# Routing worked out inside the last shared turn instead of after it

### Which function is being tuned?

```python
logits = xf @ gate_w                                   # 512 -> 8 experts
top_logits, top_idx = jax.lax.top_k(logits, 2)
top_gates = jax.nn.softmax(top_logits, axis=-1)
gates = jnp.sum(jax.nn.one_hot(top_idx, E) * top_gates[..., None], axis=1)
h = gelu(jnp.einsum('nd,edh->neh', xf, w1) + b1)
out_e = jnp.einsum('neh,ehd->ned', h, w2) + b2
routed = jnp.einsum('ne,ned->nd', gates, out_e)
shared = gelu(xf @ shared_w1 + shared_b1) @ shared_w2 + shared_b2
return (routed + shared).reshape(B, S, D)
```

### What was edited?

The logits and the choice of turn b + 1 are taken in turn b, behind its second down-projection. In the last turn the ranks follow the first up-projection, and VectorE works out the positions and the first pass's comparisons between its other work; GpSimd takes two of the products. The one-hot product of the first pass stands at the end of that turn, the second pass's comparisons and product behind and among the first three steps of the tiles. The first seven gathers of the first pass, like those of the second before, come as two halves: the rows first (all but the last before the sums are stored), then the sums. For that a token's row in DRAM is laid out as two halves of 528 numbers, the first padded by zeros.

```diff
             in_turns(pool, turn)
+            pool.wait_ge(hi_step, 1)
+            place = hi_hot[:, 0:TT, 1, :]
+            nc.gpsimd.tensor_scalar(hi_hot[:, 0:TT, 0, :], place, part[:, 0:1], None, ALU.mult).then_inc(hi_step, 1)
+            pool.wait_ge(hi_step, 2)
+            nc.gpsimd.tensor_tensor(place, place, lanesb[:, 0:TT].unsqueeze(2).to_broadcast([P, TT, HALF_TILES]),
+                                    ALU.mult).then_inc(hi_step, 1)
...
             pool.wait_ge(tokens_ready, 1)
+            for m in range(AHEAD - 1):
+                gather_rows(0, m)
             pool.wait_ge(base_stored[0], 16 * B + 1)
-            for n in range(AHEAD):
-                gather(n)
+            gather_rows(0, AHEAD - 1)
+            for m in range(AHEAD):
+                gather_sums(0, m)
+            for m in range(AHEAD):
+                pool.wait_ge(c_sums[m], 16)
+                pool.sem_inc(c_base[0], 1)
+            pool.wait_ge(tokens_ready, 2)
             for n in range(TILES):
                 scatter(n)
...
# VectorE
+            def choice(b):
...
+                until(dve, lg_done, b, 1)
+                step(nc.vector.tensor_scalar(L[:, :, :], PS[:, 0, 0:NT * E_].rearrange("p (i e) -> p i e", e=E_),
+                                             wdown[:, 2:3], None, ALU.mult))
+                dve.sem_inc(lg_read[0], 1)
+                choose(b, 0, step)
+                choose(b, 1, step)
+                nc.vector.tensor_tensor(dlt[:, :], v12[:, 1, :], v12[:, 0, :], ALU.subtract).then_inc(dlt_ready[0], 1)
+                dve.sem_inc(oh_ready[0], 1)
...
+            def lo_place(k):
+                of = slice(k * TT, (k + 1) * TT)
+                nc.vector.tensor_tensor(lo_hot[k][:, :, :], lanesb[:, :].unsqueeze(1).to_broadcast([P, TT, P]),
+                                        lohi[:, 0, of].unsqueeze(2).to_broadcast([P, TT, P]),
+                                        ALU.is_equal).then_inc(lo_ready, 1)
...
                 if first:
                     columns(0)
+                    choice(0)
                     biases()
-                until(dve, lg_done, b, 1)
...
-                choose(b, 0, step)
                 lows(0)
-                choose(b, 1, step)
...
+                gates(b, step, first)
+                if last:
+                    positions()
+                    hi_place(0)
                 lows(1)
-                gates(b, step, first)
                 lows(2)
                 gate_pieces(b, step)
                 lows(3)
...
                 largest(emax[:, 2:3], row[:, WB1:WB1 + FE].bitcast(F32), AX).then_inc(e_max[0], 1)
+                if last:
+                    lo_place(0)
                 until(dve, h1_loaded, b, 16)
                 for i in range(NT):
...
+                    if i == 1 and not last:
+                        choice(b + 1)
                     if i == 2:
                         expert_scales(b, row)
+                if last:
+                    tokens(0)
+                    experts()
                 until(dve, e_high, b, 2)
...
+            until(dve, e_low, B - 1, 1)
+            lo_place(1)
             dve.wait_ge(experts_ready, 1)
...
+            def between(k):
+                if k == -1:
+                    hi_place(1)
+                if k == 0:
+                    tokens(1)
-            in_steps(dve, step)
+            in_steps(dve, step, between)
# TensorE
                     last.then_inc(up_done[0], 1)
+                    if last_turn and f == 0:
+                        ranks()
...
+                    if i == 1 and not last_turn:
+                        logits(b + 1)
+                if last_turn:
+                    place(0)
...
+            def between(k):
+                if k == 0:
+                    place(1)
+            in_steps(pe, step, between)
```

More of the change, by code:

```diff
@@ L156, in attention_phase @@
         x2 = wstage[:, 1, :].rearrange("p (r c) -> p r c", r=NT)
-        x2p = sb("x2p", [P, NT, 2, C], F16)
+        x2row = sb("x2row", [P, NT, 2 * HALF], F16)
+        x2p = x2row[:, :, 0:2 * C].rearrange("p r (a c) -> p r a c", a=2)
         ps_s1 = ps("ps_s1", [P, 2, 512], F32)
@@ L464, in _ @@
             pool.wait_ge(consts_set, 5 + G)
+            nc.gpsimd.memset(x2row[:, :, 2 * C:], 0.0).then_inc(consts_set, 1)
+            pool.wait_ge(consts_set, 6 + G)
             nc.gpsimd.memset(KS[KPARTS:P, :, :, :], MUNIT).then_inc(consts_set, 1)
-            pool.wait_ge(consts_set, 6 + G)
+            pool.wait_ge(consts_set, 7 + G)
             def prepare(hs):
@@ L1171, in ffn_phase @@
         xT = ring_all[:, 2 * NT * C:3 * NT * C].bitcast(F16).rearrange("p (k a n) -> p k a n", k=KT, a=2)
[L1172 to L1176, removed]
+        base = ring_all[:, (RING - 2) * 2 * HALF:RING * 2 * HALF].rearrange("p (i c) -> p i c", i=NT)
+        B_SECOND, B_FIRST, B_ROW = 0, 1, 2
+        past = 2 * WROW + TT * P // 2
+        lo_hot = [big[:, at:at + TT * P // 2].bitcast(BF16).rearrange("p (n m) -> p n m", m=P) for at in (0, 2 * WROW)]
+        hi_hot = big[:, past:past + 2 * TT * HALF_TILES].bitcast(BF16).rearrange("p (n a m) -> p n a m", a=2, m=HALF_TILES)
         wall = sb("f_wall", [P, 4], F32)
@@ L1289, in ffn_phase @@
         lg_read = signal("f_lg_read", 1, "dve")
-        g_step = signal("f_g_step", 20, "dve")
+        l_step = signal("f_l_step", 12, "dve")
+        g_step = signal("f_g_step", 8, "dve")
         dlt_ready = signal("f_dlt_ready", 1, "dve")
@@ L1329, in ffn_phase @@
         c_y = signal("c_y", 1, "dve")
+        c_gather = [signal("c_gather%d" % z, 16, None) for z in range(RING)]
+        c_sums = [sem("c_sums%d" % m) for m in range(AHEAD)]
         c_store = [signal("c_store%d" % z, 16, None) for z in range(RING)]
@@ L1353, in tile, with in_steps @@
             return t + z // RING, z % RING
-        def in_steps(eng, step):
+        def in_steps(eng, step, between):
             for k in (-2, -1, 0):
                 step(0, k, RING)
+                between(k)
             with eng.Fori(0, FULL) as t:
@@ L1458, in gather, with gather_rows, gather_sums @@
                     pool.wait_ge(c_store[z][0], 16 * t)
[L1459 to L1472, removed]
+                pool.sem_inc(c_base[0], 1)
+                nc.gpsimd.indirect_dma_start(
+                    out=ring[:, z, :], out_offset=None, in_=rows_dram,
+                    in_offset=bass.IndirectOffsetOnAxis(ap=from_i[:, n:n + 1], axis=0)).then_inc(c_gather[z][0], 16)
+            def gather_rows(k, m):
+                n = k * HALF_TILES + m
+                t, z = n // RING, n % RING
+                if t:
+                    pool.wait_ge(c_store[z][0], 16 * t)
+                nc.gpsimd.indirect_dma_start(
+                    out=ring[:, z, 0:HALF], out_offset=None, in_=halves_dram,
+                    in_offset=bass.IndirectOffsetOnAxis(ap=half_i[:, k, 0, m:m + 1], axis=0)).then_inc(c_gather[z][0], 16)
+            def gather_sums(k, m):
+                z = (k * HALF_TILES + m) % RING
                 nc.gpsimd.indirect_dma_start(
                     out=ring[:, z, HALF:2 * HALF], out_offset=None, in_=halves_dram,
-                    in_offset=bass.IndirectOffsetOnAxis(ap=half_i[:, 1, n - HALF_TILES:n - HALF_TILES + 1], axis=0)
-                ).then_inc(c_sums[n - HALF_TILES], 16)
+                    in_offset=bass.IndirectOffsetOnAxis(ap=half_i[:, k, 1, m:m + 1], axis=0)).then_inc(c_sums[m], 16)
             def scatter(n):
@@ L1502, in _ @@
                         pool.wait_ge(c_store[z][0], 16 * ((HALF_TILES - z + RING - 1) // RING))
-                    for m in range(n + 1, n + AHEAD):
-                        gather_sums(m)
                     for m in range(AHEAD - 1):
-                        pool.wait_ge(c_sums[m], 16)
+                        gather_sums(1, m)
+                    for m in range(AHEAD - 1):
+                        pool.wait_ge(c_sums[m], 32)
                         pool.sem_inc(c_base[0], 1)
-                if n + AHEAD < TILES:
+                if HALF_TILES <= n + AHEAD < HALF_TILES + AHEAD - 1:
+                    gather_rows(1, n + AHEAD - HALF_TILES)
+                elif n + AHEAD < TILES:
                     gather(n + AHEAD)
@@ L1590, in step @@
                     gates(*tile(t, k))
+            def between(k):
+                pass
             act.wait_ge(experts_ready, 1)
-            in_steps(act, step)
+            in_steps(act, step, between)
         @block.vector
@@ L1638, in _ @@
                                        hup[:, 0:1].unsqueeze(2).to_broadcast([P, NT, 3])))
[L1639 to L1642, removed]
+            nc.vector.tensor_tensor(ydn[:, :], hdn[:, :], wdown[:, 1:2], ALU.mult).then_inc(scaled, 1)
+            dve.wait_ge(scaled, 2)
+            dve.wait_ge(b1_loaded, 16 * 5)
             def biases():
@@ L1689, in per_expert, with step @@
                 return ap.unsqueeze(2).to_broadcast([P, NT, E_])
+            def choice(b):
+                n = [0]
```

(129 more changed lines are left out.)

66 lines of the change are left out of this document (11 added, 55 removed).

### What did one profiled run look like?

How to read it: one execution, slowest core, us unless ns; L and a number is a source line. 1 busy time by engine, 2 the same in 40 slices (tenths; PEclk the granted TensorE clock), 3 DMA queues, 4 the chain that set the end, 5 groups by cost and what they waited for, 6 DMA issues and landing times. The chain is left out here.

```text
span 1442.6 us, 29613 instructions
## 1 busy us (share of the span) xinstructions
PE 1137.3 (79%) x9888; PEld 635.6 (44%) x9937; DVE 893.2 (62%) x1843; ACT 754.8 (52%) x1212; POOL 410.6 (28%) x537
## 2 busy tenths in 40 slices
PE   3348788888888887888878741999999379997996
PEld 1224345344444443444434321444444167775774
DVE  4664465766657666576634344666666857774785
ACT  1526466465674665747635422343343057775784
POOL 4126302203122032121310202010011057665674
PEclk8568999999999999999979865999999679998998
DMA  4061430524405334153232122353353057765773
GB/s 153 29 175 39 111 104 13 180 74 106 139 19 161 103 83 132 49 154 110 67 101 71 60 103 80 118 205 126 124 201 119 31 192 242 238 196 181 233 245 119
DMA packets 84908, 179.88 MB, mean 125 GB/s; under 512 B 11505, under 2 KB 34289, under 8 KB 81780
## 3 DMA queue, kind: packets, MB, share of 16 engines
q1 hardware_dynamic: 66260, 117.84, 26.8%
q0 software_dynamic: 18592, 61.33, 13.5%
HBM read 110.57 MB, written 71.63 MB: 126 GB/s over the span
## 5 line engine op out<-in xcount | busy, mean ns | idle before, releaser
L847 DVE TENSOR_REDUCE mx<-ps_s 128x2 f32<-128x256 f32 (+3 forms) x256 | 209.8, 819 | 141.6 <-PE ps_s L1021 140.6
L649 ACT ACTIVATE pT<-ps_s,escale 128x1024 f32<-128x1024 f32 (+3 forms) x256 | 203.7, 796 | 173.7 <-PE ps_s L1052 172.7
L1019 PE MATMUL ps_s<-big 96*128 96x384 f16 (+3 forms) x512 | 138.5, 322 | 65.4 <-DVE mx L847 41.2
L1050 PE MATMUL ps_s<-big 101*128 101x256 f16 (+3 forms) x512 | 137.8, 321 | 41.4 <-DMA big<-mT 21.4
L1859 DVE COPY big<-f_ew 128x1024 int32 (+1 forms) x156 | 110.0, 706 | 35.4 <-PE f_ps L2008 19.4
L479 POOL TENSOR_TENSOR parts<-qk,parts 128x512 f16<-128x512 f32 x64 | 74.5, 1164 | 200.4 <-ACT parts L609 200.2
L2008 PE MATMUL f_ps<-f_xgT,big 128*128 128x128 f16 x1872 | 121.6, 223 | 6.0 <-ACT f_xgT L1560 6.0
L2020 PE MATMUL f_ps<-big,f_gp 128*128 128x512 f16 x468 | 115.2, 382 | 0.7 <-DVE f_gp L1865 0.7
L2008 PEld LDWEIGHTS f_ps<-f_xgT,big 128*128 128x128 f16 x1872 | 112.0, 100 | 6.5 <-issue 6.1
L1019 PEld LDWEIGHTS ps_s<-big 96*128 96x128 f16 x512 | 51.8, 102 | 139.4 <-DVE mx L847 74.5
L1466 POOL DMA_INDIRECT f_ring<-token_rows,f_from_i x72 | 86.2, 1198 | 88.7 <-DVE f_to_i L1849 45.7
(11 more groups left out here) (301 smaller groups left out, 2093.6 us busy)
## 6 DMA issues: line engine op xcount, KB each, us to landing
big<-qk_rows SPq DMA_DIRECT2D x96, 256.0 KB, 5.3
qk_rows<-parts SPq DMA_DIRECT2D x64, 256.0 KB, 5.6
token_rows<-f_ring SPq DMA_DIRECT2D x8, 1088.0 KB, 5.3
h_rows<-h SPq DMA_DIRECT2D x8, 1024.0 KB, 4.4
wstage<-h_rows SPq DMA_DIRECT2D x8, 1024.0 KB, 8.1
h_rows<-wstage SPq DMA_DIRECT2D x32, 256.0 KB, 4.3
token_rows<-x2p SPq DMA_DIRECT2D x32, 256.0 KB, 2.1
f_ring<-token_rows SPq DMA_DIRECT2D x8, 1024.0 KB, 6.9
```

Of the source, the lines that this page charges most:

```text
L649: nc.scalar.activation(pT[:, k % 2, 2 * q:2 * q + 2, 0:w], ps_s2[:, :, 0:w], ACT.Exp, scale=escale[:, 0:1]).then_inc(p_ready[0], 1)
L847: nc.vector.tensor_reduce(mx[:, g % 2, i, 2 * q:2 * q + 2], ps_s1[:, :, 0:(i + 1) * P], axis=AX, op=ALU.max).then_inc(s1_read[0], 1)
L1019: nc.tensor.matmul(ps_s1[:, e, 0:(i + 1) * P], QS[0:KPARTS, g, j, i * P:(i + 1) * P], KS[0:KPARTS, g, j, 0:(i + 1) * P], start=True, stop= ...
L1050: nc.tensor.matmul(ps_s2[:, e, 0:w], KS[0:KPARTS + MROWS, g, j, s * P:(s + 1) * P], QS[0:KPARTS + MROWS, g, j, s * P:N], start=True, stop= ...
```

### How fast was the old version?

| what | value |
|---|---|
| time, median of 3 runs | 1441.4 us (1441.15 to 1443.45) |
| the profiled execution's own time | 1444.5 us |
| its span in the profile | 1442.6 us |
| busy: TensorE, VectorE, ScalarE, GpSimd | 1137.3, 893.2, 754.8, 410.6 us |
| 1076 to 1130 us (last two shared turns): TensorE busy, granted clock | 46.22 of 54 us, 0.98 |
| 1130 to 1160 us (routing): TensorE busy, VectorE busy, granted clock | 4.52 and 25.51 of 30 us, 0.50 |
| 1200 to 1300 us (tiles): TensorE, VectorE, GpSimd busy | 96.21, 76.52, 68.31 of 100 us |

### What was expected?

TensorE only waits between the eighth shared turn and the routed tiles; the first scatter comes 16 us earlier (20 less 3 to 4 given back), the loop gains 2: 1441.4 - 16 - 2 = 1423.4. Predicted 1423 us, 1416 to 1431.

### Faster or slower?

New time over old: 0.9954, so close to no change.

The changed kernel takes 1440.57 us (median of 20 runs, 1429.95 to 1448.12), the kernel before 1445.87 us in its 20 runs beside it (1441.15 to 1453.91). The ratio is 0.9954, with a 95% interval of 0.9936 to 0.9972: faster by 0.46%, some 6.6 us (the two medians alone are 5.3 us apart), where 18 were forecast.

The account below looks back on a forecast made before the run.

Parts of the forecast that it names:

- the first pass's numbers: Between last shared turn and routed tiles: numbers ready near 1135 us instead of about 1155.1, 20 us earlier.
- the three terms of the sum: Numbers 20 us earlier, 3 to 4 us given back before the first scatter, 2 us won in the loop.
- First step that failed: Last shared turn: positions and one high comparison between two VectorE residuals start the down-projections some 3.6 us later.
- The 2 us that the low comparison was to cost: Last shared turn: the low comparison of 4.42 us on VectorE delays the down-projections by another 2 us.
- Second step: Before the first scatter: fourteen half gathers and the second pass's VectorE work give back 3 to 4 us.
- Third step: Shared loop: logits and choice move into the down-projections, waits ahead of the first shrink; 0.3 us per turn, 2 in all.
- The strongest way to the other side: Shared loop: choice (2.9 us) overflows VectorE's wait, pushes expert scales in seven turns, 20 us, giving 1445; slower 0.04.

### Why the forecast had the right side and more than twice the gain

**The main cause.** The kernel gained some 6.6 us because most of the time that the early routing wins is handed back before the first scatter. Routing inside the last shared turn brings the first gather 16.5 us nearer to the start of that turn's up-projections (56.3 to 39.8 us), but the stretch from the first gather to the first scatter grows from 18.3 to 27.5 us, so the first scatter comes only 7.3 us earlier. From there to the end it takes 266 to 268 us in all eight kernels traced, whatever was changed ahead of it. The shared turns lose 1.9 us. Together with 2.3 us after the first scatter, which lie within the spread of that stretch, this gives 7.7 us in the traces; the times show 0.46%, some 6.6 us. Against the forecast's 18 us, 3.5 are missing at the first pass's numbers and so at the first gather (16.5 won instead of 20), some 5 between gather and scatter, and 3.9 in the shared turns, and 2.3 came unforeseen behind the scatter. The side was forecast rightly, and the routing does come earlier; each of the three terms of the sum was too good.

**What made the gain.** With GpSimd's two products on VectorE, the stretch from the last up-projections' start to the end was 330.6 us, 12.3 less than before. With positions and comparisons then put behind the last turn instead of inside it, it was 340.5 us, 9.9 more: the place inside the turn is worth most of these 12.3 us. The new order behind the turn (the second pass later, the gathers in halves) brings the first gather 10.7 us forward as well, but hands 9.7 of that back before the first scatter. Both figures rest on one traced execution of each kernel.

**First step that failed: the last turn's length.** The forecast let the positions and one high comparison delay the last turn's down-projections by 3.6 us; they start 8.6 us later (21.5 instead of 12.9 us after the up-projections). The forecast left GpSimd's two products out, as work on another engine. While they ran, VectorE's gate pieces took 3.17 and 2.16 us instead of 0.41 and 0.19 us, and TensorE waited 9.99 us in all. With the products on VectorE (0.57 and 1.46 us) the pieces were short again and the down-projections started 3.2 us earlier, 5.4 us later than before the change. Without the products' own 2.0 us that is 3.4, so the term of 3.6 was right: what failed is that the products stood at nothing. The 2 us that the low comparison was to cost did not come in this form: TensorE's own first down-projection took 4.87 us at a granted clock of 0.58, as long as the comparison's 4.41, and all four took 14.6 us instead of 12.5. That these are some 2 us more is luck: with positions and comparison behind the turn the four took 14.1 us as well, the first of them 4.30 us at a granted clock of 0.66.

**Second step: what is handed back, sized at 3 to 4 us, measured 9.2 us.** The forecast counted fourteen half gathers at 1.24 us each, where seven whole ones had stood, and VectorE's work for the second pass among the first tiles. The gathers took 24 us to issue, not 17. One of them took 4.10 us instead of 0.95, beside VectorE's low comparison of 4.42 us; with the comparison done twice, two took 4.1 us and the first scatter came 3.8 us later. With the first seven gathers whole again the stretch from first gather to first scatter was 22.6 us: the halves are 4.9 us of the 9.2. The other 4.3 us are about what one such comparison costs, but no run took the second pass's work out of that stretch, so that it causes them is not shown.

The Trainium skill, "SBUF — State Buffer", section "Who interferes with whom", says that a VectorE instruction with two inputs in SBUF contends with a GpSimd instruction that reads SBUF, and that the second to issue waits until the other has finished. For GpSimd's products the traces agree: the long gate pieces have two such inputs, the products read SBUF, and the pieces end within 0.4 us of the products. They also show that the order decides: in the changed kernel the operation ahead of the gate pieces (`f_gp`, two inputs in SBUF) went through in 0.75 us beside the first product, which took 4.50 us; with the gathers whole the same operation took 3.59 us, and the product 3.92. For the gathers the same section says otherwise: it infers that a `tensor_tensor` does not stall the writing of a DMA's descriptors on GpSimd. Here a gather's issue took 4.10 us beside such an operation and ended 0.8 us behind it, and the measurement decides.

**Third step: the loop, 2 us won by the forecast, 1.9 us lost.** The forecast took the logits and the choice of the next turn, moved behind the second down-projection, as free, and expected TensorE's waits just ahead of the first down-projection to shrink. Of these the wait of 2.7 us for the gate pieces did disappear, while the down-projection's own, which the forecast named with 0.30 us, grew to about 0.5. And the logits behind the second down-projection put 1.36 us between the experts' maxima and the scales; the weights' load for the next turn then starts later, lands 8.8 us after its issue, and VectorE waits 0.4 us for it before the next maxima. TensorE's wait for the maxima grew from 2.8 to 6.3 us. With logits and choice back at the turn's head it was 2.8 us again, and the shared turns up to the last took 200.6 us instead of 203.3.

**What held.** The strongest way to the other side, that the choice would push the experts' scales by its length in each turn, did not happen: ahead of the last turn the choice ran from 1100.38 to 1103.63 us, and the third down-projection's result, for which VectorE waits next, was ready at 1103.66. That it fitted is in part luck: 0.03 us were to spare, and only since the logits' 1.36 us on TensorE, which the forecast did not count, made the gap longer.

### What carries over to other kernels?

Moving small work into another stage has to be counted on every engine that it touches: two products given to an idle GpSimd cost VectorE more (4.7 us) than doing them itself (2.0 us). Starting data earlier is worth only what the next engine in the chain passes on; here GpSimd's queue of gathers and the first scatter behind it decided, so look for the event from which the rest of the kernel takes a constant time and sum to that. Work put into a gap of a loop can lengthen the chain that runs around the loop, even when the gap itself is large enough: here 1.36 us of logits between two links of that chain let the wait at its end grow by 3.5 us, more than the 2.7 us that the move saved.

### What did the runs show of the hardware that was not expected?

An indirect gather's issue on GpSimd, 0.95 us by itself, took 4.10 us beside a VectorE comparison of 4.42 us with two inputs in SBUF, and 4.10 and 4.16 us beside two of them. In the other direction a VectorE operation on 32 numbers per partition took 2.16 us instead of 0.19 beside a GpSimd product.

After 9.99 us with next to no work in the last turn, TensorE's down-projection took 4.87 us instead of 2.76. The windows of the changed kernel show the granted clock after the five times (TensorE, weight loads, VectorE, ScalarE, GpSimd) of each stretch:

```profile
1106.70:1117.70 11.00, 10.93 (x50) 4.81 (x51) 8.26 (x24) 6.68 (x8) 0.00 (x0) 1.00 0.83 279
1117.70:1127.70 10.00, 0.02 (x1) 0.06 (x2) 9.72 (x17) 1.50 (x2) 6.80 (x2) 0.73 0.04 15
1128.20:1133.40 5.20, 5.16 (x14) 1.72 (x15) 5.20 (x4) 0.26 (x1) 0.00 (x0) 0.58 0.00 0
1133.40:1142.80 9.40, 9.40 (x43) 3.89 (x42) 5.59 (x20) 0.28 (x1) 0.00 (x0) 1.00 0.00 0
```

0.58 in the third stretch means that most of it ran at the lower level, 1.2 GHz; by the fourth it was at 2.4 GHz again. So the work behind an idle stretch can run at the lower level, which cost 2.1 us here. How long the stretch was does not settle it: with positions and comparisons behind the turn, 0.27 us of work in 2.35 us were followed by a down-projection of 4.30 us (granted clock 0.66), while in the kernel before 0.33 us of work in 2.47 us were followed by one of 2.76 us (1.00). What decides between the two is not shown.
